# Attention with two layer norms on 8 cores: maxima turned in two matmuls of 64 rows, a reordered first stage, and the last sums in two banks

## The diff under test

In steps that hold turned maxima, the one transpose of the 128 x 64 tile becomes two matmuls of 64 rows against an identity. The first stands in front of the scores of rows 64 to 127; the second stands behind the first shifted scores, waits until the first has ended, and has the scores of rows 0 to 63 behind it. The tile is 128 columns wide now, and the result is fp32. In the first stage, four light matmuls go; the values of the second sequence are computed after the first scores, into a bank of the ring, and ScalarE copies them out; GpSimd splits in pieces of 256 columns; two transfers move from GpSimd's queue to SyncE's and one on ScalarE's queue stands ahead of a copy. The sums of the last two stages are kept in two banks by half, and the last two chunks are computed one half after the other, with a copy after each half.

```diff
-PLACED_BY_SP, PLACED_BY_ACT, PLACED_BY_POOL = 6, 1, 5
+PLACED_BY_SP, PLACED_BY_ACT, PLACED_BY_POOL = 8, 1, 3
...
-LAST_CHUNKS = [(7, 1), (7, 2), (7, 3)]
+LAST_WHOLE, LAST_HALVES = [(7, 1)], [(7, 2), (7, 3)]
...
+VALUES_AT = -9
...
-        max_parts = sb("max_parts", [P, 2, ROW_KINDS, TILES], bf16)
+        max_wide = sb("max_wide", [P, P], bf16)
+        max_parts = max_wide[:, 0:ROW_KINDS * MAXIMA].rearrange("p (h a t) -> p h a t", h=2, a=ROW_KINDS)
...
-        values_banks = [banks[:, 2 + b, :] for b in range(BATCH)]
+        values_banks = [banks[:, 2, :], banks[:, RING, :]]
...
-        out_banks = [banks[:, 1 + half, :] for half in range(2)]
+        out_banks = [banks[:, 2 * half, :] for half in range(2)]
+        last_sum_banks = [SUMS, 1]
+
+        def sums(m, half, j):
+            bank = last_sum_banks[half] if m // 2 == DUOS - 1 else SUMS
+            return banks[32 * j:32 * j + 32, bank, halves[half]]
...
+            place(sp, 0, K_SIDE, MIDDLE, gather_done[0])
...
+                    pe.wait_ge(v_read[1], 1)
+                elif n == 1:
...
-            def scores(step):
+            def scores(step, halves_now=(1, 0)):
...
-                    pe.wait_ge(v_read, BATCH)
+                    pe.wait_ge(qk_read, 4 * PIECES[0])
+                    pe.wait_ge(v_read[0], 1)
...
-                for h in (1, 0):
+                for h in halves_now:
                     rows = rows_of(h)
                     mm = pe.matmul(pair[:, h, :], qk_slot[rows, m, 0, u, P * c:P * c + P], qk_slot[rows, m, 1, u, :],
                                    start=True, stop=True)
-                mm.then_inc(s_full, 1)
+                if halves_now[-1] == 0:
+                    mm.then_inc(s_full, 1)
...
+                own_bank = m // 2 == DUOS - 1
+                if first and half == 1 and own_bank:
+                    pe.wait_ge(s_read, ALL_STEPS - 1)
                 for j in range(GH):
-                    mm = pe.matmul(o_ps[32 * j:32 * j + 32, halves[half]], v_slot[:, m % V_SLOTS, c, j, :],
+                    mm = pe.matmul(sums(m, half, j), v_slot[:, m % V_SLOTS, c, j, :],
                                    probs[:, m % 2, c, j // 2, j % 2, halves[half]],
-                                   start=first and half == 0, stop=last, skip_group_check=True)
+                                   start=first and (half == 0 or own_bank), stop=last, skip_group_check=True)
                 mm.then_inc(pv_done, 1)
...
             def whole_chunk(m, c):
 
                 sum_bank_for(m, c)
                 pe.wait_ge(p_ready, 2 * (m * STEPS + TILES + c + 1))
-                for j in range(GH):
-                    mm = pe.matmul(o_ps[32 * j:32 * j + 32, :], v_slot[:, m % V_SLOTS, c, j, :], probs[:, m % 2, c, j // 2, j % 2, :],
-                                   start=False, stop=c == TILES - 1 and m % 2 == 1, skip_group_check=True)
+                for half in range(2):
+                    for j in range(GH):
+                        mm = pe.matmul(sums(m, half, j), v_slot[:, m % V_SLOTS, c, j, :],
+                                       probs[:, m % 2, c, j // 2, j % 2, halves[half]],
+                                       start=False, stop=False, skip_group_check=True)
                 mm.then_inc(pv_done, 2)
...
             def transposed_maxima(n):
                 bank = next_bank("maxima")
                 pe.wait_ge(msplit, (n + 1) * MSPLIT_STEPS)
-                pe.transpose(bank[0:ROW_KINDS * MAXIMA, 0:P // 2].bitcast(bf16),
-                             max_parts[:, :, :, :].rearrange("p h a t -> p (h a t)"), ident_b[:, :]).then_inc(maxima_full, 1)
+                pe.matmul(bank[:, 0:P], max_wide[:, :], ident_b[:, :], start=True, stop=True).then_inc(maxima_full, 1)
+
+            def half_of_maxima(bank, n, h):
+                if h == 0:
+                    pe.wait_ge(msplit, (n + 1) * MSPLIT_STEPS)
+                rows = rows_of(h)
+                return pe.matmul(bank[:, HALF * h:HALF * h + HALF], max_wide[rows, :], ident_b[rows, HALF * h:HALF * h + HALF],
+                                 start=True, stop=True)
...
-            light(PAUSE, 0)
+            light(PAUSE - 1, 0)
             raw_projection(0)
-            light(PAUSE, 0)
+            light(1, 0)
             join_weights(2)
             raw_projection(1)
-            pe.wait_ge(qk_read, 4 * PIECES[0])
-            values(1)
-            light(2, 0)
+            light(1, 0)
 
             for at in range(-LEAD, TAIL_AT):
                 if (n := maxima_at(at)) is not None:
                     if n == 0:
                         pe.wait_ge(setup_g, SETUP_ALL)
-                    transposed_maxima(n)
+                    maxima_bank = next_bank("maxima")
                 if (d := duo_at(at, TURNED)) is not None:
                     turned_values(d)
                 step, ahead = shifted_step(at), score_step(at)
+                if n is not None:
+                    half_of_maxima(maxima_bank, n, 0).then_inc(half_turned, 1)
+                    scores(ahead, (1,))
                 if step is not None:
                     shifted_scores(step, 0)
-                if ahead is not None:
+                if n is not None:
+                    pe.wait_ge(half_turned, n + 1)
+                    half_of_maxima(maxima_bank, n, 1).then_inc(maxima_full, 1)
+                    scores(ahead, (0,))
+                elif ahead is not None:
                     scores(ahead)
                 if step is not None:
                     shifted_scores(step, 1)
                 for m, c, half in values_halves_at(at):
                     weighted_values(m, c, half)
+                if at == VALUES_AT:
+                    pe.wait_ge(raw_read, 1)
+                    values(1)
...
-            for m, c in LAST_CHUNKS:
+            for m, c in LAST_WHOLE:
                 whole_chunk(m, c)
 
             last = DUOS - 1
-            for half in range(2):
+
+            def turned_last(half):
                 pe.wait_ge(last_o_read, half + 1)
                 for i in range(2):
                     t = 2 * half + i
                     mm = pe.transpose(last_turned[half][:, P * i:P * i + P], o_sum[:, last % 2, P * t:P * t + P], ident[:, :])
                 mm.then_inc(last_o_turned, 1)
+
+            for half in range(2):
+                for m, c in LAST_HALVES:
+                    pe.wait_ge(p_ready, 2 * (m * STEPS + TILES + c + 1))
+                    for j in range(GH):
+                        mm = pe.matmul(sums(m, half, j), v_slot[:, m % V_SLOTS, c, j, :],
+                                       probs[:, m % 2, c, j // 2, j % 2, halves[half]],
+                                       start=False, stop=c == TILES - 1, skip_group_check=True)
+                mm.then_inc(last_pv_done, 1)
+            for half in range(2):
+                turned_last(half)
...
                 act.wait_ge(table_full, swapped + 1)
                 act.copy(cos_sin[:, swapped, :], banks[:, 3 + swapped, :]).then_inc(table_read, 1)
             high(0, Q_SIDE)
+            middle(0, Q_SIDE)
             round_read(0)
-            middle(0, Q_SIDE)
             high(0, K_SIDE)
             middle(0, K_SIDE)
             round_read(1)
-            raw_copy(0)
             act.wait_ge(fills, 4)
             place(act, 0, K_SIDE, LOW, placed_by_act)
+            raw_copy(0)
             round_read(2)
             raw_copy(1)
 
                     act.wait_ge(maxima_full, n + 1)
                     if n >= 2:
                         act.wait_ge(mrow_done[n % 2], (n // 2) * 16)
-                    act.copy(max_t[:, n % 2, :], next(maxima_banks)[0:ROW_KINDS * MAXIMA, 0:P // 2].bitcast(bf16)) \
+                    act.copy(max_t[:, n % 2, :], next(maxima_banks)[0:ROW_KINDS * MAXIMA, 0:P]) \
                         .then_inc(maxima_read, 1)
+                if at == VALUES_AT:
+                    act.wait_ge(v_full, 2)
+                    act.copy(v_nat[:, 1, :, :], values_banks[1].rearrange("p (t d) -> p t d", d=D)).then_inc(v_read[1], 1)
                 if at in ROUNDS_AT:
                     round_read(W_ROUNDS + ROUNDS_AT.index(at))
                 if at in LATE_RAWS_AT:
                     exp(step)
 
             last = DUOS - 1
-            act.wait_ge(pv_done, 2 * STAGES * TILES)
             act.wait_ge(o_turned, last - 1)
             for half in range(2):
-                act.copy(o_sum[:, last % 2, halves[half]], o_ps[:, halves[half]]).then_inc(last_o_read, 1)
+                act.wait_ge(last_pv_done, half + 1)
+                act.copy(o_sum[:, last % 2, halves[half]], banks[:, last_sum_banks[half], halves[half]]).then_inc(last_o_read, 1)
             for half in range(2):
                 act.wait_ge(last_att_full, half + 1)
                 act.copy(att[:, 1, halves[half]], last_back[half]).then_inc(last_att_ready, 1)
...
-            for b in range(BATCH):
-                dve.wait_ge(v_full, b + 1)
```

(33 more changed lines are left out.)

## The program it belongs to

```python
def attn(x, wq, wk, wv, wo):
    xq, xk, xv = (jnp.einsum('bsh,oh->bso', x, w).reshape(B, S, 16, 8) for w in (wq, wk, wv))
    xq, xk = _apply_rope(xq, cos, sin), _apply_rope(xk, cos, sin)
    scores = jnp.einsum('bqhd,bkhd->bhqk', xq, xk) / np.sqrt(8)
    probs = jax.nn.softmax(scores, axis=-1)
    out = jnp.einsum('bhqk,bkhd->bqhd', probs, xv).reshape(B, S, 128)
    return jnp.einsum('bso,ho->bsh', out, wo)

x = _layernorm(x + attn(x, wq, wk, wv, wo), axis=-1)
x = _layernorm(x + jnp.einsum('bsi,oi->bso', x, jnp.sign(ffn_weight)), axis=-1)
```

## Baseline

| | |
|---|---|
| time, median of 3 runs | 123.0 us (122.68, 123.0, 124.47) |
| time of the profiled execution | 122.74 us |
| its span, slowest core (others from 119.6) | 120.9 us |
| TensorE busy | 112.5 us, 93% of the span |
| VectorE busy | 95.0 us, 79% |
| ScalarE busy | 88.6 us, 73% |
| GpSimd busy | 42.2 us, 35% |
| chain that ended last, TensorE's share | 85% |
| chain that ended last, ScalarE's share | 8% |
| granted TensorE clock of the cores | 0.989 to 1.0 |

### One profiled run, no edit

One profiled execution on the slowest core, in us unless ns is written; L12 is line 12 of the kernel. 1 busy time (PEld: TensorE's weight loads), 2 busy tenths in 40 slices (PEclk: granted clock), 3 DMA queues, 4 the chain that ended last, 5 costly groups with the idle time before them and its releaser, 6 DMA issues.

```text
span 120.9 us, 2424 instructions; the slowest of 8 cores (119.6 to 120.9 us)
## 1 busy us (share of the span) xinstructions
PE 112.5 (93%) x870; PEld 39.1 (32%) x870; DVE 95.0 (79%) x115; ACT 88.6 (73%) x187; POOL 42.2 (35%) x116
## 2 busy tenths in 40 slices
PE   6999899999999999998999999899999999999740
PEld 2253535425222222222322222322222242332420
DVE  6328944999999899998999999899999882450360
ACT  4032652353899999998899999889999887883471
POOL 1262799989620934311302112031130130006040
PEclk9999999999999999999999999999999999999996
DMA  3860144834764865943006006003400000000202
GB/s 94 204 241 0 43 105 102 219 58 127 140 179 122 234 173 125 236 99 85 11 5 166 18 5 166 16 5 88 96 0 11 3 5 2 4 5 0 87 0 87
DMA packets 10156, 10.18 MB, mean 84 GB/s; under 512 B 2300, under 2 KB 7712, under 8 KB 10144
## 3 DMA queue, kind: packets, MB, share of 16 engines
q1 hardware_dynamic: 9552, 9.46, 30.9%
q0 software_dynamic: 256, 0.26, 1.0%
q10 hardware_dynamic: 336, 0.30, 0.8%
HBM read 4.25 MB, written 4.72 MB: 74 GB/s over the span
## 4 chain that ended last, share of the span: by engine, by line
PE 85%; ACT 8%; DVE 1%; issue 1%; POOL 1%; POOLq 1%
PE banks L521 22%; PE banks L481 17%; PE banks L501 10%; PE banks L555 6%; PE banks L531 6%; PE banks L592 4%; ACT probs L737 4%; PE banks L608 3%; PE banks L603 3%; PE banks L588 3%; PE banks L538 2%; PE banks L596 2%; PE banks L629 2%; PE banks L546 1%; PE banks L623 1%; ACT o_sum L804 1%
## 5 line engine op out<-in xcount | busy, mean ns | idle before, releaser
L860 DVE TENSOR_REDUCE neg_max<-banks 128x2 f32<-128x1024 f32 x64 | 74.6, 1220 | 2.1 <-PE banks L501 1.8
L737 ACT ACTIVATE probs<-banks 128x512 f32<-128x512 f32 x128 | 68.4, 597 | 5.7 <-PE banks L481 3.5
L481 PE MATMUL banks<-qk_slot 64*128 64x512 bf16 x128 | 38.2, 383 | 1.3 <-ACT probs L737 1.3
L501 PE MATMUL banks<-qk_slot 64*128 64x512 bf16 x128 | 35.9, 382 | 0.0
L521 PE MATMUL banks<-probs,v_slot 128*32 128x256 f32 x400 | 31.3, 390 | 0.0
L994 POOL CAST max_parts<-neg_max 128x8 bf16<-128x8 f32 x16 | 3.1, 191 | 48.3 <-DVE neg_max L860 48.2
L481 PEld LDWEIGHTS banks<-qk_slot 64*128 64x128 bf16 x128 | 8.7, 93 | 27.0 <-ACT probs L737 18.8
L521 PEld LDWEIGHTS banks<-probs,v_slot 128*32 128x32 f32 x400 | 8.2, 108 | 17.3 <-issue 9.7
L501 PEld LDWEIGHTS banks<-qk_slot 64*128 64x128 bf16 x128 | 6.8, 93 | 3.6 <-DVE neg_max L860 2.2
L531 PE MATMUL banks<-probs,v_slot 128*32 128x512 f32 x56 | 7.0, 601 | 0.0
L592 PE MATMUL banks<-warm 128*128 128x512 bf16 x13 | 5.5, 594 | 0.9 <-POOL warm L936 0.9
(11 more groups left out here) (86 smaller groups left out, 109.4 us busy)
## 6 DMA issues: line engine op xcount, KB each, us to landing
qk_slot<-qk_scr SPq DMA_DIRECT2D x12, 256.0 KB, 3.7
qk_scr<-parts SPq DMA_DIRECT2D x4, 384.0 KB, 4.8
qk_scr<-qk_slot SPq DMA_DIRECT2D x4, 256.0 KB, 4.1
qk_scr<-parts SPq DMA_DIRECT2D x4, 256.0 KB, 4.2
x_all<-x_t SPq DMA_DIRECT2D x2, 256.0 KB, 3.8
qk_scr<-parts SPq DMA_DIRECT2D x4, 128.0 KB, 3.9
qk_slot<-parts SPq DMA_DIRECT2D x15, 32.0 KB, 1.9
qk_slot<-parts POOLq DMA_DIRECT2D x8, 32.0 KB, 1.9
```

The lines of the kernel that those rows point to most:

```text
L481: pe.matmul(bank, qk_slot[rows, m, 1, u, P * c:P * c + P], qk_slot[rows, m, 0, u, :], start=True, stop=True).then_inc(t_full, 1)
L501: mm = pe.matmul(pair[:, h, :], qk_slot[rows, m, 0, u, P * c:P * c + P], qk_slot[rows, m, 1, u, :], start=True, stop=True)
L737: act.activation(probs[:, m % 2, c, u, h, :], next(shifted_banks), ACT.Exp, scale=SCALE).then_inc(p_ready, 1)
L860: dve.tensor_reduce(neg_max[:, n % 3, :, c], score_pair(step), AX.X, ALU.max, negate=True).then_inc(s_read, 1)
```

## Timing with the edit

Slower: a run takes 1.1% more time than it did.

The changed kernel takes 124.23 us (median of 20 runs, 123.66 to 126.12) against 122.91 us (122.64 to 124.66, 20 runs) before: a ratio of 1.0109, with a 95% interval of 1.0093 to 1.0125. It is 1.1% slower, where 1% faster was forecast, and outside the range. The ratios leave out runs over 1.5% above the fastest of their kernel, or with half of the cores behind the others at a lower clock; in profiles where a core stands out, it issues its first placement at 13.1 to 13.2 us instead of 10.0 to 11.5 us and is otherwise like the rest.

The account below looks back on a forecast made before the run. VectorE was taken to bound the long middle once overlap shrank TensorE's extra; 0.3 (maxima) + 0.5 (first stage) + 0.4 (tail) = 1.2 us off 123.0 us gave 121.8 us, range 120.5 to 123.5 us.

Parts of the forecast that it names:

- The turned maxima cost 0.30 us of TensorE's time, overlap hides most of it: 0.3 us won.: Long middle: overlap shrinks TensorE's 0.30 us extra to roughly 0.1 us; 0 to 1.0 us won over 16 units, likeliest 0.3.
- First stage: 0.5 us won.: Before and between first scores: four light matmuls go, second values product moves; 0.2 to 0.9 us reaches the end, likeliest 0.5.
- both conditions: First stage: placement of the first operands still has to land, and the moved values product delays the second scores; no size given.
- Tail: 0.4 us won.: Last three chunks: with two banks the first half's copy lies under the second half's matmuls; 0.3 to 0.6 us, likeliest 0.4.
- The way to the other side: Each of 16 units: maxima reach ScalarE some 0.25 us later, stalling exponentials; 4.0 us lost, about 125.8 us; slower by over 2%: 0.07.

## Review

### Why the prediction was wrong

**The main cause: the maxima turned in two halves reach ScalarE later.** In every unit (four steps, eight exponentials) ScalarE copies the turned maxima out before it goes on with exponentials, and with two halves that copy starts about 0.2 us later. With the maxima turned by one matmul ahead of the scores again, and all else of the change kept, the ratio to the kernel before was 0.9968 (0.9929 to 1.0008) instead of 1.0109, and the stretch from the first placement (the first copy of split Q and K into the operands) to the end fell from 110.79 to 109.32 us. These 1.47 us are more than the whole 1.31 us by which that stretch had grown. They divide like this:

- 0.70 us lie in the three units in which ScalarE copies the maxima and then a bank of sums (5.97 us each for two of them and 6.35 us for the third, against 5.74 and 6.11 us). ScalarE stood idle there for 0.53 us before the copy, with one matmul for 0.30 us.
- 0.26 us lie in units 1 and 2, counted from 0, where the copy also starts 0.15 to 0.18 us later.
- 0.22 us lie in unit 12, and this is not the lateness of the copy: the rows of maxima for the next unit landed late on all eight cores, after 2.7 to 3.2 us instead of 1.8 us, and with the copy latest of all (below) this unit took 4.66 us.
- 0.20 us lie ahead of the first exponential and 0.09 us in the tail; these were not taken apart.

That the units with a sum pay for lateness, and for nothing else of the split, was shown by one matmul of 128 rows in the place of the second half. The copy then started 0.59 us after TensorE's first work in the step, instead of 0.50 us (two halves) or 0.27 us (one, in front), and such a unit took 6.06 us, against 5.97 and 5.74 us.

**"The turned maxima cost 0.30 us of TensorE's time, overlap hides most of it: 0.3 us won."** This is the step that failed, and its sign was wrong: 1.47 us were lost. The step with turned maxima was 1.41 us before and 1.40 us after, though the half and the scores beside it did start together. The prediction had itself worked out that VectorE's 4.66 us bound a unit that TensorE could do in 4.74 us, so 0.08 us a unit was all that could be won, and it counted on 0.06 us at best. It then priced only how long TensorE was occupied, and put the time at which ScalarE's copy could start at nothing in its sum. A plain unit took 4.66 to 4.72 us with two halves and with one matmul.

**"First stage: 0.5 us won."** Also wrong in sign: from the first placement to the first exponential it was 0.6 us longer (0.44 us less to the first reduction, 1.05 us more behind it). With four light matmuls (fillers whose results nobody reads) fewer and the second values product moved behind the first scores, TensorE was ready for the scores 1.5 us earlier, 7.34 us instead of 8.85 us after the first placement. But the first reduction came only 0.44 us sooner, because the two transfers that moved to SyncE's queue landed later, and TensorE stood 1.1 us waiting for the last of them. With these two transfers back on GpSimd's queue the first reduction came another 1.05 us sooner. The values product then cost its whole length, since behind the first scores TensorE sets VectorE's pace: 10.19 us from first reduction to first exponential became 11.24 us, and 10.35 us with the product alone put ahead of the scores again. The prediction named both conditions (placement still has to land, the moved product delays the second scores) and put no time on either. The two losses do not add: the product put back alone won 0.92 us and the transfers put back alone 1.09 us, but with the maxima and the product both put back, returning the transfers as well changed the median stretch by 0.02 us only.

**"Tail: 0.4 us won."** Right, with 0.51 us, from 11.32 to 10.81 us. The copy of the first half of the last sums now starts at 112.61 us, under the matmuls of the second half, which end at 113.36 us. No run took this part back alone.

**The way to the other side** that the prediction named was a copy of the maxima some 0.25 us late in each of 16 units, for 4.0 us. The mechanism was there, and 0.22 us was its size in the units with a sum. The price was too high, because in most units ScalarE has exponentials in hand when the maxima come and waits less than 0.1 us for them. The mechanism was left out of the forecast of 121.8 us and stood only beside it, all or nothing. The measured 124.23 us lie between the two.

In sum: with the maxima, the values product and the two transfers as before, what is left of the change ran at 0.9897 (0.9872 to 0.9921) of the kernel before. That is fewer light matmuls, smaller pieces on GpSimd, one transfer ahead of a copy on ScalarE's queue, and the last sums in two banks; none of these was tried by itself. Counted from the first placement, this rest won 1.01 us, the values product and the transfers together cost 0.85 us and the halves 1.47 us, which makes the 1.31 us. That the rest alone came to about what was forecast of the whole is chance, since the forecast counted on gains from the parts that lost.

### What to carry to other kernels

Before splitting an operation to overlap it, look at who waits for its result: three places where the consumer stood idle for it cost 0.70 us here, and by the forecast's own figures the producer could have saved at most 0.08 us in each of 16 units. Of work moved out of a stage, ask whether it leaves a wait (then it was free there) or busy time. And a transfer added to a queue costs its issue time to everything behind it: here 0.6 us each, straight into the first scores.

### What was not expected of the hardware

- Seventeen placements of 32 KB on SyncE's queue are issued about 0.63 us apart (0.50 us on GpSimd's queue), and the one that was last to matter landed 1.88 us after its issue. The Trainium skill, "DMA: Bandwidth & Descriptors", under "Issuing engines are not separate DMA queues", says that spreading transfers over engines only saves the time to initiate them, "which is usually small relative to the DMA itself". The saving here is just that time, but it is a third of the transfer and decided 1.05 us.
- With two halves, and in no kernel with one matmul, the rows of maxima for the unit behind unit 12 landed late on all eight cores. In the profiled run of the changed kernel they took 3.2 us on core 2 (first line) and 2.7 us on core 0 (second line):

```profile
DMA to landing us min/median/max: 3.2/3.2/3.2
...
DMA to landing us min/median/max: 2.7/2.7/2.7
```

  The DMA packets in the traces show what coincides with it. On all 24 cores of the three kernels with halves (the changed one, and those with the values product or the two transfers put back alone), a 16 KB packet of an instruction queue (q8 in the page) starts 0.63 to 0.89 us after the issue of these 16 KB of rows, ahead of the rows' own packets, which start 1.2 us after it. The rows then land after 2.7 to 3.3 us. On all 40 cores of the other five kernels, the one before included, the packet starts 1.48 to 2.22 us after the issue, when the rows' packets have ended (by 1.46 us), and the rows land after 1.8 us. So the rows of these 24 cores came late where an instruction packet lay ahead of them. That made unit 12 4.88 us long in the median, and 5.19 us on core 2, instead of 4.66 us, in the changed kernel. No run moved that packet alone, so that it is the cause is argued from the coincidence, and why it comes earlier with halves is not shown.
- The first rows of maxima took 1.7 us to land on one core and 4.1 us on another in the same place of the same program, with the values product and the maxima both put back. On the three late cores (2, 4 and 6) a 16 KB instruction packet starts 1.31 to 1.36 us after the issue, among the rows' packets. On the five others it starts at 1.52 us or later, or long before. With the two transfers put back as well, core 4 alone was late (4.1 us), and there the packet starts only at 2.04 us, so this coincidence does not account for every case.
